# One activation for both banks of key scores, and transposes moved between steps

## What was changed

Three edits and what belongs to them. Turning x for batch b + 2, and its splits, go from after the output of step s = 4 (the splits: from s = 5) to before the values of step s = 4. In the first batch DVE makes the query latents whole, and the key rope sum and the low parts of the rope weights go to POOL. One activation over both banks takes the place of two. Beside these, the weight units of steps 60 to 63 are turned before the key scores of their step and not after, and the output of group 30 is made after two blocks of the first chunk and not before it. The order of the engines that split the units stays: ScalarE takes a step's exponential first, then its units.

```diff
@@ tensor, step(n) @@
                 if s == 2 and 1 <= b < NB - 1:
                     turn_q(t, 1)
+                if s == 4 and b + 2 < NB:
+                    turn_x(t, 2)
                 if n % 2 == 0 and 0 <= n // 2 - 1 < GROUPS:
                     values(n // 2 - 1)
                 if n % 2 == 0 and 0 <= (n - 6) // 2:
                     output((n - 6) // 2)
+                if n < LAST:
+                    for u in units_at(n):
+                        turn_unit(u)
                 if 0 < n < LAST and (n % 2 == 1 or n >= LAST - 4):
                     key_scores(n, 0)
                     key_scores(n, 1)
...
-                if s == 4 and b + 2 < NB:
-                    turn_x(t, 2)
...
                 if n == LAST:
                     turn_mx(Step(0, 0), 0)
-                for u in units_at(n):
-                    turn_unit(u)
-                if n == LAST:
-                    output(GROUPS - 2)
+                    for u in units_at(n):
+                        turn_unit(u)
@@ tensor, chunk @@
-                    if first and j == 2:
+                    if first and j < 2:
+                        if j == 1:
+                            output(GROUPS - 2)
+                    elif first and j == 2:
                         output(GROUPS - 1)
@@ scalar @@
-            def exps(n, k):
-                act.wait_ge(st_full, 2 * n + k + 1)
+            def exps(n):
+                act.wait_ge(st_full, 2 * n + 2)
                 m = n // 2
                 if m >= 2:
                     act.wait_ge(u_full, m - 1)
-                act.activation(E[:, m % 2, k, :, n % 2, :], ST[k].rearrange("p (q j) -> p j q", j=2), ACT.Exp,
+                act.activation(E[:, m % 2, :, :, n % 2, :], ps[:, 2:4, :].rearrange("p k (q j) -> p k j q", j=2), ACT.Exp,
                                scale=SCALE) \
-                    .then_inc(exp_done, 1)
+                    .then_inc(exp_done, 2)
@@ scalar and vector, step(n): split_x moved, after exps(n) and before u_copy @@
-                if s == 5 and b + 2 < NB:
-                    split_x(t, 2)
+                if s == 4 and b + 2 < NB:
+                    split_x(t, 2)
@@ vector, start @@
+            def first_z_norm(i, bank):
+                dve.wait_ge(zrstd_done, i + 1)
+                dve.scalar_tensor_tensor(ztmp[:, i, :], bank[:, 0:QL], zmv[:, i, 0, 0:1], lnws[:, 0:QL],
+                                         ALU.subtract, ALU.mult).then_inc(zscaled, 1)
+                dve.tensor_scalar(zkn[:, 0, i, 0:SPARE], bank[:, QL:QL + SPARE], zmv[:, i, 1, 0:1], zrstd[:, i, 1:2],
+                                  ALU.subtract, ALU.mult)
+                dve.tensor_tensor(krtmp2[:, i, :].rearrange("p (z e) -> p z e", z=2),
+                                  bank[:, QL + KVL:QL + P].rearrange("p (z e) -> p z e", z=2)[:, ::-1, :],
+                                  sinT[:, i, :].rearrange("p (z e) -> p z e", z=2), ALU.mult).then_inc(f_lo, 1)
+                dve.wait_ge(zscaled, i + 1)
+                dve.scalar_tensor_tensor(zq[:, i, :], ztmp[:, i, :], zrstd[:, i, 0:1], lnbs[:, 0:QL],
+                                         ALU.mult, ALU.add).then_inc(first_zq, 1)
...
-            z_norm(t0, 0, 0)
-            z_norm(t0, 0, 1, S1B)
+            first_z_norm(0, F)
+            first_z_norm(1, S1B)
             query_weights(0, 0)
             query_weights(0, 1)
-            query_weights_rope()
             split_q(t0, 0, ST0, 1)
@@ gpsimd, start @@
-            z_affine(t0, 0, 0)
-            z_affine(t0, 0, 1)
+            first_key_rope(0)
+            first_key_rope(1)
+            query_weights_rope(0, 0)
+            query_weights_rope(0, 1)
             key_weights(1)
             rope_sum(t0, 0)
-            query_weights_rope(0)
+            query_weights_rope(1, 0)
             rope_sum(t0, 1)
-            query_weights_rope(1)
+            query_weights_rope(1, 1)
```

More of the change, by code:

```diff
@@ L214, in build @@
         wqr_lo = [sem(f"wqr_lo_{g}") for g in range(2)]
+        first_zq = sem("first_zq")
         xpow_done, consts_set = sem("xpow_done"), sem("consts_set")
@@ L376, in turn_q @@
             def turn_q(t, dj, bank=F):
-                t.need(pe, z_done, 2, 2 * dj + 2)
+                if t.b + dj == 0:
+                    pe.wait_ge(first_zq, 2)
+                else:
+                    t.need(pe, z_done, 2, 2 * dj + 2)
                 t.need(pe, f_lo, 5, 5 * dj + (4 if bank is F else 3))
@@ L394, in query @@
                     pe.wait_ge(wq_lo, 2 * (dq // 4) + 2)
-                    pe.wait_ge(wqr_lo[dq // 4], dq // 4 + 1)
+                    pe.wait_ge(wqr_lo[dq // 4], 2)
                 if dq >= LEAD or t.b > 0:
@@ L643, in x_norm @@
                 t.need(act, z_done, 2, 2 * dj)
+                if t.b + dj == 1:
+                    act.wait_ge(first_zq, 2)
                 for i in range(TT):
@@ L779, in step @@
                 if n == 0:
-                    exps(0, 0)
-                    exps(0, 1)
+                    exps(0)
                     split_x(t, 1)
@@ L813, in step @@
                 if 0 < n < LAST - 4 and n % 2 == 0:
-                    exps(n, 0)
-                    exps(n, 1)
+                    exps(n)
                 if s == 2 and 1 <= b < NB - 1:
                     split_q(t, 1)
+                if s == 4 and b + 2 < NB:
+                    split_x(t, 2)
                 if n % 2 == 0 and 0 <= n // 2 - 1 < GROUPS:
@@ L970, in query_weights @@
                       (Wq1[0], Wq2s)[part][rows, heads, 0:KVL]).then_inc(wq_lo, 1)
[L972 to L978, removed]
             def values_weights():
@@ L1053, in step @@
                     rope(t, s + LEAD)
-                if s == 5 and more:
-                    split_x(t, 2)
                 if s == 6 and more:
@@ L1070, in step @@
                     split_q(t, 1)
+                if s == 4 and more:
+                    split_x(t, 2)
                 if s == 5 and 1 <= b:
@@ L1207, in _ @@
             dve.wait_ge(first_loaded, 16 * 2)
+            dve.wait_ge(ln_loaded, 32)
             z_stats(t0, 0, 0)
             z_stats(t0, 0, 1, S1B)
-            z_norm(t0, 0, 0)
-            z_norm(t0, 0, 1, S1B)
+            first_z_norm(0, F)
+            first_z_norm(1, S1B)
             query_weights(0, 0)
             query_weights(0, 1)
-            query_weights_rope()
             split_q(t0, 0, ST0, 1)
@@ L1248, in z_affine, with first_key_rope @@
                 pool.tensor_tensor(zq[:, i, :], ztmp[:, i, :], lnbs[:, 0:QL], ALU.add).then_inc(z_done, 1)
+            def first_key_rope(i):
+                pool.wait_ge(f_lo, 2 + i)
+                pool.tensor_tensor(zkn[:, 0, i, KVL:P], krtmp[:, i, :], krtmp2[:, i, :], ALU.add).then_inc(z_done, 1)
             def rope_sum(t, dq):
@@ L1275, in key_weights, with query_weights_rope @@
                 pool.memset(wk_s[:, heads, SPARE], 0.0).then_inc(wk_folded, 1)
-            def query_weights_rope(part):
-                heads = slice(HG, 2 * HG)
-                pool.wait_ge(wqr_hi, 2)
+            def query_weights_rope(g, part):
+                heads = slice(g * HG, (g + 1) * HG)
+                pool.wait_ge(wqr_hi, g + 1)
                 rows, dst, raw_, hi = ((slice(0, P), Wq1[1], wqr1_s, Wq1[0]), (slice(0, QK2), Wq2l, wqr2_s, Wq2s))[part]
                 pool.tensor_tensor(dst[rows, heads, KVL:P], raw_[rows, heads, :], hi[rows, heads, KVL:P].bitcast(F32),
-                                   ALU.subtract).then_inc(wqr_lo[1], 1)
+                                   ALU.subtract).then_inc(wqr_lo[g], 1)
             def values_weights(part):
```

## The program it belongs to

```
x = hidden_states                                  # 8 x 256 x 256, f32
x = x + mla(layernorm(x))       # q = LN(h Wqa) Wqb + rope part; kv latent 64 + rope 64; 16 heads
x = x + ffn(layernorm(x))       # silu(h G) * (h U) D, weights = cubic spline of control points
x = x + gated(layernorm(x))     # (h Win_x conv * D) * silu(h Win_z) Wout
x = x + ffn(layernorm(x))       # the same ffn again
def mla(h):
    q_latent = layernorm(h @ q_a.T, w, b);  kv_latent = layernorm((h @ kv_a.T)[..., :64], w, b)
    scores = (q_nope @ k_nope + rope(q) @ rope(k)) * scale
    return softmax(scores) @ v @ o_w.T
```

## Where the time went without the edit

| | before |
|---|---|
| median of 3 runs | 748.43 us (747.89 to 749.58) |
| the profiled execution, its own time | 749.27 us |
| its span in the profile | 747.3 us |
| PE / PEld busy | 725.6 us (97%) / 596.7 us (80%) |
| DVE / ACT / POOL busy | 479.1 (64%) / 366.1 (49%) / 278.3 us (37%) |
| mean granted TensorE clock | 0.998 |

### One profiled run, no edit

The page is one execution under the profiler, slowest core; times in us unless marked ns, Lnnn a source line. Parts: engine busy times, 40 slices in busy tenths (PEclk is TensorE's granted clock), DMA queues, the critical chain, the costliest instruction groups (busy, mean ns, idle before and its releaser), DMA issues.

```text
span 747.3 us, 12626 instructions
## 1 busy us (share of the span) xinstructions
PE 725.6 (97%) x4260; PEld 596.7 (80%) x4260; DVE 479.1 (64%) x840; ACT 366.1 (49%) x698; POOL 278.3 (37%) x250
## 2 busy tenths in 40 slices
PE   8799999999999999999999999999999999999997
PEld 8656777768768777777767888888888888888886
DVE  4787786878787797777967353534766653535333
ACT  3547576675757677577764232323233333323221
POOL 6675677676766767675821000000000000000000
PEclk9999999999999999999999999999999999999999
DMA  9443233333333323233221000000000000000000
GB/s 287 137 129 98 61 90 83 86 86 76 99 66 82 93 67 84 66 101 78 54 65 65 8 1 1 0 0 1 1 1 0 1 1 1 29 0 28 1 28 29
DMA packets 57080, 40.80 MB, mean 55 GB/s; under 512 B 33216, under 2 KB 46400, under 8 KB 56896
## 3 DMA queue, kind: packets, MB, share of 16 engines
q1 hardware_dynamic: 43584, 25.00, 13.6%
q10 hardware_dynamic: 13440, 15.09, 6.5%
HBM read 26.16 MB, written 2.23 MB: 38 GB/s over the span
## 4 chain that ended last, share of the span: by engine, by line
PE 88%; DVE 5%; DMA 2%; issue 2%; SPq 1%; ACT 1%; POOL 1%; DVEq 0%; ACTq 0%
PE ps L83 21%; PE ps L84 21%; PE ps L85 20%; PE ps L460 7%; PE ps L443 7%; PE ps L415 4%; PE ps L299 2%; PE ps L403 2%; PE ps L402 2%; DMA X<-in_x 1%; DVE Qt L1009 1%; PE ps L348 1%; DVE xnm L1125 1%; DVE negmax L990 1%; DVE QT_lo L894 0%
## 5 line engine op out<-in xcount | busy, mean ns | idle before, releaser
L1141 DVE SCALAR_TENSOR_TENSOR htmp<-ps,silu 128x512 f32<-128x512 f32 x64 | 44.3, 692 | 136.0 <-PE ps L85 125.1
L1345 POOL TENSOR_TENSOR mrstd<-mvare,half 128x4 f32<-128x4 f32 x12 | 16.0, 1331 | 262.1 <-DVE mvare L1118 262.0
L639 ACT ACTIVATE H_hi<-htmp 128x512 fp32r<-128x512 f32 x80 | 50.6, 632 | 127.6 <-DVE htmp L1141 127.6
L990 DVE TENSOR_REDUCE negmax<-ps 128x4 fp32r<-128x1024 f32 x64 | 78.0, 1219 | 48.2 <-PE ps L415 47.7
L853 ACT ACTIVATE silu<-ps 128x512 f32<-128x512 f32 x80 | 47.8, 598 | 100.8 <-PE ps L85 100.8
L1255 POOL TENSOR_TENSOR Qt<-Qt,turned 128x512 f32<-128x512 f32 x64 | 85.0, 1328 | 29.9 <-issue 24.5
L1306 POOL TENSOR_TENSOR rows_s<-rows_s,sprod 128x768 f32<-128x768 f32 x40 | 75.6, 1890 | 23.5 <-DMA turned<-Qt 17.8
L688 ACT ACTIVATE E<-ps 128x512 f32<-128x512 f32 x128 | 73.2, 592 | 13.7 <-PE ps L85 6.5
L1009 DVE TENSOR_TENSOR Qt<-ps,cs_s 64x1024 f32<-64x1024 f32 x63 | 77.4, 1228 | 2.9 <-PE ps L403 1.0
L85 PE MATMUL ps<-Wd_hi,H_lo 128*128 128x256 f32 x256 | 72.4, 283 | 0.0
L84 PE MATMUL ps<-Wd_lo,H_hi 128*128 128x256 f32 x256 | 72.4, 283 | 0.0
(11 more groups left out here) (165 smaller groups left out, 1855.4 us busy)
## 6 DMA issues: line engine op xcount, KB each, us to landing
rB<-rdram SPq DMA_DIRECT2D x64, 128.0 KB, 3.0
turned<-Qt SPq DMA_DIRECT2D x126, 64.0 KB, 2.0
basis_s<-in_basis ACTq DMA_DIRECT2D x42, 128.0 KB, 2.3
Wn<-rows_s ACTq DMA_DIRECT2D x24, 128.0 KB, 2.1
QT_hi<-negmax SPq DMA_DIRECT2D x128, 1.0 KB, 2.0
wo_s<-in_wo ACTq DMA_DIRECT2D x4, 512.0 KB, 4.1
out_x<-X SPq DMA_DIRECT2D x4, 512.0 KB, 2.9
wqb_s<-in_wqb SPq DMA_DIRECT2D x2, 768.0 KB, 9.1
```

The lines of the kernel that those rows point to most:

```text
L639: return act.activation(dst, src, ACT.Copy, **kw)
L990: dve.tensor_reduce(negmax[:, n % 2, :, :], ps[:, 0:2, :].rearrange("p i (j k) -> p i j k", k=SEQ), AX.X, ALU.max, negate=True).then_inc(m ...
```

## Measured

Change in run time: +0.73%.

The changed kernel takes 754.93 us, median of 4 runs (754.24 to 756.00), against 748.24 us of the kernel before in the same comparison. The ratio is 1.0073, 95% interval 1.0052 to 1.0093: slower by about 5.5 us (0.0073 x 748.24). The plain difference of the two medians is 6.7 us; four runs of each do not tell these two apart. The forecast was no change, 748.2 us, with 750.6 us as the upper end.

The account below looks back on a forecast made before the run. TensorE, 97% busy, was taken to bound the kernel, so only its gaps count. 748.4 - 4.2 (batches) + 4.2 (tail), with 0 for exponential and start, gave about 748.4, taken as 748.2 us; 8 in 10 between 745.3 and 750.6.

Parts of the forecast that it names:

- End of attention: Steps 61 to 64: two unit stalls of +2.2 us, values +0.8 and +1.2, less 0.9 and 1.3 taken back; net +4.2 us.
- The fused exponential: In attention steps: starts later, ends about where the second of two did, TensorE has other work in between; 0.
- Turning x earlier: In six batches: the latents' wait for the low part of x, 4.2 us in all, goes; -4.2 us.
- The start: Before step 0: query weights move from 18.97 to about 19.9, query latent transposes still start near 20.0; 0.
- The slower case that the forecast named: End of attention: unit stalls overlap less, first chunk also waits for its last split; tail +7, 751 us; slower overall 0.23.

## Review

### Why the prediction was wrong

The forecast was that the gain in the batches and the loss at the end of attention cancel, 748.2 us; measured were 754.93 us, ratio 1.0073 (1.0052 to 1.0093), 5.5 us slower. Attention has steps 0 to 63. In the traces the stretch from the key scores of step 59 to the end took 6.4 us more where 4.2 was forecast, and the steps ahead of it gave back nothing where 4.2 us was forecast.

**The main cause.** The weight units of steps 60 to 63 are turned ahead of the key scores, while ScalarE still copies the units of a step behind the exponential of that step, and that exponential waits for the key scores. TensorE then waits 1.99 and 2.03 us for the low part of the unit before, and 0.69 and 1.16 us for exponentials that the units covered before. From the key scores of step 59 to the end the kernel takes 6.41 us more (388.57 against 382.16). With the units alone put back behind the key scores it took 747.50 us, ratio 0.9977, and that stretch fell to 381.84 us. One exponential over both banks in place of two makes the waits longer: with two exponentials again and all else as changed it took 749.95 us, ratio 1.0004. With the units left ahead, but their copies made before the exponential, it took 748.44 us, ratio 0.9984, and 382.77 us in the stretch.

**End of attention, mechanism right, size wrong.** It was forecast at +4.2 us, with two waits of 2.2 us and 0.8 and 1.2 us at the values; these came as 1.99, 2.03, 0.69 and 1.16. That the two waits came near 2.2 is in part luck: with two exponentials they were 1.52 and 1.56 us, and what the one exponential added had been put at nothing. The sum left out two larger things. Behind the second wait the granted clock fell to 0.50, the 1.2 GHz level, and the matmuls of key scores 63 went at 0.43 us from start to start; with TensorE kept busy in that wait they went at full rate and the stretch to the values fell from 4.08 to 2.78 us, so the clock cost 1.30 us. The Trainium skill, page "TensorE: Matmul & The Clock Gate", section "What's actually happening", states that the array runs at 1.2 or 2.4 GHz by how busy the engine has been; the trace agrees, 1.10 us busy of 3 and then 0.50. And the values of step 60 already waited 0.69 us for the fused exponential where they had waited 0.21. Smaller ones are new waits of 0.27 and 0.20 us for split operands in the first chunk, and the eight matmuls of a unit behind a wait, which took 1.23 and 1.42 us and not 1.03.

**The fused exponential, forecast at 0: the step that failed outright.** The forecast said that the one exponential ends about where the second of two did and that TensorE always has other work in between. It saves ScalarE 7.9 us in all (73.2 to 65.3), and no trace shows a gain from that; it ends 0.4 to 0.5 us later, since it starts only when the second bank is full. That shows wherever ScalarE's result is the next thing awaited. With two exponentials in place of one, nothing else changed, the kernel took 749.95 us, ratio 1.0004, and the last stretch was 3.76 us shorter: 0.9 us at the units, 1.4 at the values, 1.3 of the clock, which did not fall behind waits of 1.5 us. The order of the units alone, on the kernel before, cost 2.8 us (752.34 us, ratio 1.0038; 2.6 us in the last stretch), and the one exponential with the units behind the key scores cost nothing in that stretch (381.84 us against 382.16). The two edits together cost more than apart, which a sum of separate terms could not give.

**Turning x earlier, forecast at -4.2 us: the wait went, the gain mostly did not stay.** The forecast counted six waits in six batches. One of the six, 0.56 us, stands ahead of step 0 and is not touched by the change, and the first batch had none; five waits of 0.73 us, 3.7 us, could go. They went, and with the matmuls around them the trace gains 1.0 us at that place in each of batches 1 to 5, 5.1 in all. But steps 0 to 59 as a whole took 332.51 us against 332.09. In the first batch 1.45 us was lost: 0.48 because the split of the queries stood behind the longer exponential (a wait of 1.71 us, before 1.22), and 0.97 with the transposes, which now came before ScalarE had normalised x (a wait of 0.69 us); that this is the cause is read from the place in the trace, as the run with x at the old place in that batch met a fallen clock just there. Another 1.4 us went back in the step behind the place of the gain, 0.17 us in four batches and 0.74 in the fifth. The rest went back mostly in waits of the key scores, 0.59 us at step 10, 0.65 at step 40 and 0.76 at step 48, where a row of maxima that comes by DMA landed late, up to 3.0 us after its issue and not 2.0. Four kernels that are the same program up to step 59 took 332.51, 331.89, 331.36 and 329.72 us there. From the times of these four, less what their last stretch cost, the gain of the steps before 59 is estimated at 0.9 to 2.8 us, each of the four to 1.0 or 1.5 us by the intervals of the ratios. So there is a gain, under the 4.2 us of the forecast, and its size depends on how late those transfers land.

**The start, forecast at 0: the number was right, the reason was not.** The trace seems to say -1.33 us. But in the profiled execution of before, VectorE waited 2.06 us for the load of the second x; in a kernel with the old start that wait was missing and key scores 0 came at 31.34 us. From the first statistics of the latents to key scores 0 it is 19.05 us before (33.05 - 14.00) and 18.99 after (31.72 - 12.73): the new start gives 0.1 us. The forecast let the transposes of the query latents wait for the query weights, 0.9 us later than before. Counted from the same statistics these weights came 0.4 us later (18.11 - 12.73 = 5.38 us after, 18.97 - 14.00 = 4.97 before), and the transposes stood behind 20 filler matmuls of 2.66 us and waited for nothing. The idle 1.75 us ahead of them in the trace of before, on which the forecast built, belongs to that late load: in the other kernel with the old start TensorE was not idle there.

**The slower case that the forecast named** was 751 us by a tail of +7. The tail of +6.4 came; the batches did not give the 4.2 us that this time also counted on.

### What to carry to other kernels

When work of one engine is moved ahead of other work to fill a gap, move what the helper engines do for it too: an order that fits TensorE left ScalarE's copies behind an exponential that waits for the work now moved back. Before two short operations are fused, ask who waits for the first and who for the last; on an engine at 48% busy the saved 7.9 us bought nothing, and the later end was paid at every tight wait. And a wait that goes away in steady steps is not yet a gain of the whole until it is seen what the next wait there is, above all a transfer that does not get shorter.

### What the runs showed of the hardware

- Two exponentials of 128x512 in one instruction of 128x1024 take 1.02 us, and the pair before took 1.29 back to back when both banks were full: 0.27 us saved, against 0.4 to 0.5 us by which it ended later (waits of 1.71 and 1.22 us, 1.99 and 1.52 us).
- The clock does not follow the length of a wait alone. It fell to 0.50 behind a wait of 2.03 us, not behind one of 1.99 us 12 us earlier in the same execution, and in another kernel it was the other way round, with key scores 61 at 0.78 and 0.60 us a matmul and key scores 63 at 0.48 and 0.39. Behind the same wait of 1.71 us in the first batch it was 1.00 in one execution and 0.57 over four microseconds in another. At the lower level the matmuls of 512 columns start 0.43 us apart; the Trainium skill, same page, section "Wait — 56ns, not 53.3ns?", gives 426.7 ns for them, and the trace agrees.
- A transfer of 1.0 KB landed 2.0 us after its issue in the median, and up to 3.0 us after it where the key scores waited at steps 40 and 48. The Trainium skill, "DMA: Bandwidth & Descriptors", section "Anatomy of one DMA — SWDGE (gpsimd) path", gives a transfer issued by GpSimd a fixed cost of about 2.0 us and calls it roughly constant; these were issued by SyncE, the median agrees, and single transfers do not. The 1.0 us on top was worth 0.76 us of TensorE's time at step 48, and it came at different steps in the same program. The kernel before had its case too, 1.37 us at step 32. What delayed the transfers was not isolated.
